# Row sums of the squares: four transposes and two small GpSimd additions in place of four products with a column of ones

**Profile.** One profiled execution on the slowest core, in us unless ns is written; L12 is line 12 of the kernel. 1 busy time (PEld: TensorE's weight loads), 2 busy tenths in 40 slices (PEclk: granted clock), 3 DMA queues, 4 the chain that ended last, 5 costly groups with the idle time before them and its releaser, 6 DMA issues.

```text
span 1239.3 us, 19791 instructions
## 1 busy us (share of the span) xinstructions
PE 1159.7 (94%) x6433; PEld 721.3 (58%) x6466; DVE 1068.5 (86%) x1693; ACT 988.5 (80%) x1304; POOL 444.4 (36%) x684
## 2 busy tenths in 40 slices
PE   6499999999899999999999999999999999999874
PEld 2355666665556665666666555666656666655553
DVE  5898999999799998999989998899989999999642
ACT  4578888889878887888888888788978888898753
POOL 2202443433244341344343334434324443433222
PEclk9799999999999999999999999999999999999888
DMA  8010110111110111111011111011111101100000
GB/s 275 2 35 17 35 40 29 52 52 52 53 35 18 52 51 54 51 35 39 30 52 51 51 51 49 12 45 52 52 53 40 44 20 52 35 18 18 18 18 35
DMA packets 47091, 54.92 MB, mean 44 GB/s; under 512 B 3601, under 2 KB 38545, under 8 KB 46993
## 3 DMA queue, kind: packets, MB, share of 16 engines
q1 hardware_dynamic: 46992, 53.66, 14.2%
HBM read 36.88 MB, written 16.78 MB: 43 GB/s over the span
## 4 chain that ended last, share of the span: by engine, by line
PE 43%; issue 3%; DVE 2%; ACT 1%; POOL 1%; ACTq 0%; DVEq 0%; POOLq 0%
PE kvr_ps L284 12%; PE up_ps L339 5%; PE row_ps L355 5%; PE row_ps L359 4%; PE row_ps L357 4%; PE row_ps L305 4%; PE up_ps L337 4%; PE kvr_ps L315 2%; PE up_ps L294 1%; PE kvr_ps L324 1%; DVE e L692 0%; ACT u_hi L535 0%; ACT u L509 0%; DVE mixed L725 0%; DVE hist L664 0%
## 5 line engine op out<-in xcount | busy, mean ns | idle before, releaser
L284 PE MATMUL kvr_ps<-mixed,wkvr 128*128 128x512 f32 x768 | 352.3, 602 | 16.9 <-DVE mixed L725 10.0
L355 PE MATMUL row_ps<-w_hi,u_hi 128*128 128x257 f16 x1024 | 282.6, 276 | 6.9 <-DVE u_lo L737 6.2
L359 PE MATMUL row_ps<-w_hi,u_lo 128*128 128x257 f16 x1024 | 280.0, 273 | 0.0
L357 PE MATMUL row_ps<-w_lo,u_hi 128*128 128x256 f16 x1024 | 278.3, 272 | 0.0
L284 PEld LDWEIGHTS kvr_ps<-mixed,wkvr 128*128 128x128 f32 x768 | 142.2, 191 | 183.1 <-issue 164.3
L923 POOL TENSOR_TENSOR diff<-xT 128x1024 f32<-128x1024 f32 x32 | 60.6, 1895 | 463.3 <-DVE u_lo L737 442.6
L339 PE MATMUL up_ps<-hT_lo,w_tern 128*128 128x512 f16 x512 | 195.8, 382 | 7.1 <-DVE hT_lo L731 5.4
L509 ACT ACTIVATE u<-up_ps,b1f 128x512 f32<-128x512 f32 x256 | 168.4, 687 | 26.5 <-PE up_ps L339 24.7
L337 PE MATMUL up_ps<-hT_hi,w_tern 128*128 128x512 bf16 x479 | 183.1, 382 | 0.1
L737 DVE TENSOR_TENSOR u_lo<-u,u_hi 128x2048 f16<-128x2048 f32 x64 | 145.5, 2274 | 24.8 <-ACT u_hi L535 19.1
L305 PE MATMUL row_ps<-wo,rwkv 128*128 128x256 f32 x512 | 124.3, 399 | 28.4 <-DVE rwkv L708 18.2
(11 more groups left out here) (113 smaller groups left out, 1920.0 us busy)
## 6 DMA issues: line engine op xcount, KB each, us to landing
x_tok<-in_hidden SPq DMA_DIRECT2D x32, 512.0 KB, 3.5
out<-z_tok SPq DMA_DIRECT2D x32, 512.0 KB, 3.4
xT<-in_hidden_by_channel SPq DMA_DIRECT2D x48, 256.5 KB, 4.4
xT<-in_hidden_by_channel SPq DMA_DIRECT2D x16, 256.0 KB, 3.9
u<-in_L_ffn_w SPq DMA_DIRECT2D x1, 1024.0 KB, 8.5
usq<-in_L_ffn_w SPq DMA_DIRECT2D x1, 1024.0 KB, 11.5
wkvr<-in_L_attn_Wk SPq DMA_DIRECT2D x1, 256.0 KB, 2.9
wkvr<-in_L_attn_Wv SPq DMA_DIRECT2D x1, 256.0 KB, 3.5
```

The lines of the kernel that those rows point to most:

```text
L284: m = pe.matmul(kvr_ps[:, w, :], wkvr[:, w, c, h * P:(h + 1) * P], mixed[:, w, c, :], start=(c == 0), stop=(c == KC - 1))
L355: pe.matmul(row_ps[:, q % 2, 0:H + 1], u_hi[:, f, t], w2_hi[:, f, :], start=(f == 0), stop=False)
L357: pe.matmul(row_ps[:, q % 2, 0:H], u_hi[:, f, t], w2_lo[:, f, :], start=False, stop=False)
L359: m = pe.matmul(row_ps[:, q % 2, 0:H + 1], u_lo[:, f, t], w2_hi[:, f, :], start=False, stop=(f == FC - 1))
```

**Starting point.**

- median of 3 runs: 1232.39 us (1230.41 to 1239.07)
- profiled execution: 1241.11 us, its span 1239.3 us
- TensorE matmul busy: 1159.7 us, 94%
- TensorE weight load busy: 721.3 us, 58%
- VectorE busy: 1068.5 us, 86%
- ScalarE busy: 988.5 us, 80%
- GpSimd busy: 444.4 us, 36%
- mean granted TensorE clock: 0.977

**Computes.**

```python
def layer_norm(x, g, b):
    mu = jnp.mean(x, axis=-1, keepdims=True)
    var = jnp.mean(jnp.square(x - mu), axis=-1, keepdims=True)
    return (x - mu) * jax.lax.rsqrt(var + LN_EPS) * g + b
...
h = layer_norm(x, ln1_g, ln1_b)
h = jnp.einsum('bsd,hd->bsh', h, ternary_quant(w1)) + b1
h = jax.nn.gelu(h, approximate=False)
h = layer_norm(h, ln2_g, ln2_b)                      # 1024 values per token
out = jnp.einsum('bsh,dh->bsd', h, ternary_quant(w2)) + b2
```

**Patch.**

`sums` transposes the four 128x128 blocks of `sqrow` instead of multiplying them with a column of ones. The full PSUM bank is then written; ScalarE copies one column of each group of 32, sixteen values per partition instead of four. GpSimd adds the four partial sums of a token, in two additions, before the mean of the squares is taken; it issues eight small operations per tile where it issued six ahead of the last one.

```diff
-        sq_tok = sb("sq_tok", [P, Q])
+        sq_tok = sb("sq_tok", [P, Q, 4])
+        sq_pair = sb("sq_pair", [P, Q, 2])
...
                 for q in range(Q):
-                    m = pe.matmul(kvr_ps[:, SUM_BANK, q:q + 1], sqrow[:, q * P:(q + 1) * P], ones[:, 0:1],
-                                  start=True, stop=True)
+                    m = pe.transpose(kvr_ps[:, SUM_BANK, q * P:(q + 1) * P], sqrow[:, q * P:(q + 1) * P], ident[:])
                 m.then_inc(sums_ready, 1)
...
-                act.activation(sq_tok[:], kvr_ps[:, SUM_BANK, 0:Q], ACT.Copy, scale=1.0 / 32).then_inc(sums_done, 1)
+                groups = kvr_ps[:, SUM_BANK, :].rearrange("p (q g r) -> p q g r", q=Q, g=4)[:, :, :, 0]
+                act.activation(sq_tok[:], groups, ACT.Copy).then_inc(sums_done, 1)
...
-                s = 6 * i
+                s = 8 * i
                 settled(g)
                 g.tensor_scalar(rs2[:, 0, :], proj[:, :, H], 1.0 / F, 0.0, ALU.mult, ALU.add).then_inc(rs2_step, 1)
-                g.tensor_scalar(rs2[:, 1, :], sq_tok[:], 1.0 / F, 0.0, ALU.mult, ALU.add).then_inc(rs2_step, 1)
+                g.tensor_tensor(sq_pair[:], sq_tok[:, :, 0:2], sq_tok[:, :, 2:4], ALU.add).then_inc(rs2_step, 1)
                 g.wait_ge(rs2_step, s + 2)
+                g.tensor_tensor(rs2[:, 3, :], sq_pair[:, :, 0], sq_pair[:, :, 1], ALU.add).then_inc(rs2_step, 1)
                 g.tensor_tensor(rs2[:, 2, :], rs2[:, 0, :], rs2[:, 0, :], ALU.mult).then_inc(rs2_step, 1)
-                g.wait_ge(rs2_step, s + 3)
-                g.tensor_tensor(rs2[:, 3, :], rs2[:, 1, :], rs2[:, 2, :], ALU.subtract).then_inc(rs2_step, 1)
                 g.wait_ge(rs2_step, s + 4)
                 settled(g)
+                g.tensor_scalar(rs2[:, 1, :], rs2[:, 3, :], 1.0 / F, 0.0, ALU.mult, ALU.add).then_inc(rs2_step, 1)
+                g.wait_ge(rs2_step, s + 5)
+                g.tensor_tensor(rs2[:, 3, :], rs2[:, 1, :], rs2[:, 2, :], ALU.subtract).then_inc(rs2_step, 1)
+                g.wait_ge(rs2_step, s + 6)
+                settled(g)
                 g.tensor_scalar(rs2[:, 4, :], rs2[:, 3, :], 0.0, EPS, ALU.max, ALU.add).then_inc(rs2_step, 1)
-                g.wait_ge(rs2_step, s + 5)
+                g.wait_ge(rs2_step, s + 7)
                 g.tensor_tensor(rs2[:, 5, :], rs2[:, 4, :], nhalf[:, 0, :], ALU.pow).then_inc(rs2_step, 1)
-                g.wait_ge(rs2_step, s + 6)
+                g.wait_ge(rs2_step, s + 8)
```

**Outcome.** Change in run time: -0.76%.

| | before | after |
|---|---|---|
| median of 8 runs | 1233.74 us (1230.41 to 1239.70) | 1226.45 us (1224.82 to 1228.37) |
| profiled execution | 1241.11 us, span 1239.3 us | 1228.37 us, span 1226.6 us |
| TensorE matmul busy | 1159.7 us | 1139.0 us |
| GpSimd busy | 444.4 us | 508.6 us |
| mean granted TensorE clock | 0.977 | 0.982 |

The ratio is 0.9924, with a 95% interval of 0.9900 to 0.9948: the kernel became 0.76% faster, some 7 us. The spread shrank too, from 9 us to under 4 us.

What follows compares the result with a forecast made beforehand. The prediction took a ring through TensorE's up and output products, VectorE's residual, the scans and ScalarE's copy to set the pace, unshortened by the change. Its terms summed to 0 to +1 us, giving 1232 us, within 1226 to 1237 us.

Steps and rivals of the forecast that it cites:

- Nothing in it gets shorter: Pace-setting ring (up product, output product, VectorE residual, scans, ScalarE copy of the sums): no part shortens; copy may add 0.01 to 0.02 us a tile.
- the sum is 0 to +1 us: Whole kernel: copy costs under 1 us in all; last tile sets GpSimd's 0.5 us against TensorE's 0.4 us saving.
- the sums aren't on the path: TensorE before the gate product: 0.4 us freed per tile becomes wait for ScalarE's copy, 0.65 us instead of 0.24.
- The way to the other side that was named: Gate product held by TensorE's own order, not the copy: all 13 us off, about 1219 us; over 1% faster: 0.07.
- A term that was mis-sized: GpSimd: GpSimd's chain per tile: about 0.5 us longer, ending near 586.5 instead of 586.04; on the path only in the last tile.

**Why the prediction was wrong.**

The prediction had no change at all (1232 us, 0 to +1 us); measured was 0.76% less, 1226.45 us. That this lies at the lower edge of the stated range of 1226 to 1237 us is luck: nothing in the sum leads down there.

**Main cause.** The gain is an instruction fetch that no longer happens at the end of TensorE's loop body. The loop has six rounds of four tiles, and so five ends; TensorE's instruction queue moved 56 packets of 16 KB before and 19 after. Before, TensorE stood idle 2.0 to 3.3 us at four of the five loop ends of the profiled run, and its granted clock then fell from 2.4 to 1.2 GHz for 3.4 us each time. A step with such an idle took 39.7 to 40.9 us; after the change the steps over all five ends take 36.2 to 36.5, in all 15.5 us less in the profiled runs. The profiled run of the kernel before, at 1241.11 us, is well above its median of 1233.74 us. The medians are 7.3 us apart, and the change costs 1.6 us at the end (below): by this estimate, the 8.9 us are two steps of that kind, each 3.5 to 4.7 us longer than one of 36.2. The unchanged kernel with only 176 instructions without work put ahead of its loop, into waits, took 1224.92 us, against 1227.14 us for the changed kernel on the same chip. The changed kernel with 90 such instructions ahead of its loop took 1240.97 us, above the kernel before (ratio 1.0049), with 65 packets and an idle at all five ends. With eight of them behind every four transposes, which gives back the old number and places of the instructions, it took 1235.82 us (ratio 0.9987).

The Trainium skill, "Runtime: NRT & Kernel Launch", section "Instruction fetch mechanics", has the rule for this: instructions are fetched ahead in blocks of 16 KiB, and "A taken branch whose target isn't in the current 2-page window forces a DMA fetch of the target page before execution can continue". The trace agrees that the fetches are packets of 16 KB and that the wait stands at the branch. It doesn't agree with a window of two pages for TensorE: a body of 1657 instructions was repeated five times with no packet. The page also gives TensorE a memory of 2048 instructions in blocks of 256. By these figures, as an estimate, a body of 1657 or 1689 touches seven or eight of eight blocks, which would make it a matter of place.

**Step that failed: "Nothing in it gets shorter", and so "the sum is 0 to +1 us".** It was worked out for one ordinary step and taken as good for all 32. For the ordinary step it held: 35.7 us before and after. The five steps over loop ends were never looked at, though the waits of the kernel before listed 10.2 us of TensorE idle ahead of the output product in four pieces of up to 3.3 us, with no releaser. Four waits of that size needed a cause, and the change alters the number of that engine's instructions.

**What held: the sums aren't on the path.** TensorE was predicted to wait 0.65 us instead of 0.24 for the ScalarE copy of the sums; it waits 0.75. The freed time was put at 0.4 us per tile and is 0.41 (0.91 to 0.50). With eight added instructions behind the transposes, which cost TensorE 0.92 us, TensorE no longer waited for the copy, and the ordinary step still took 35.7 us. The copy of sixteen strided values takes 0.18 us where that of four took 0.17.

**The way to the other side that was named was not the one that happened.** It was a gate product held by TensorE's own order, with all 13 us coming off. The time moved that way, but the unchanged products at a better place reached 1224.92 us, so it isn't this mechanism.

**A term that was mis-sized: GpSimd.** Its chain was to grow by 0.5 us per tile and to lie on the path only in the last tile. It grew by 2.5: from 2.99 us (583.05 to 586.04) to 5.50 (576.09 to 581.59) in the step compared, and the medians of the 32 tiles are 3.0 and 5.5. The two additions account for little of it: of the operations that stayed, one went from 0.24 to 1.29 us and the power from 1.03 to 1.96. The first of them starts 0.03 us after an operation of VectorE on 128x1024 values and ends 0.11 us after it:

```profile
577.72 1.21 DVE L700 SCALAR_TENSOR_TENSOR e<-dlt,e 128x1024 f32<-128x1024 f32 x1
577.75 1.29 POOL L968 TENSOR_SCALAR rs<-rs 128x4 f32<-128x4 f32 x1 [0.20 <-POOL rs L965]
```

In ordinary steps that costs nothing, because VectorE wants the result 13 us later. But in the last tile but one VectorE's wait for the result grew from 0.27 to 1.84 us. There the same operation started with one of VectorE's and took as long:

```profile
1195.14 2.40 POOL L968 TENSOR_SCALAR rs<-rs 128x4 f32<-128x4 f32 x1 [0.20 <-POOL rs L965]
1195.14 2.29 DVE L738 TENSOR_TENSOR u_lo<-u,u_hi 128x2048 f16<-128x2048 f32 x1 [1.52 <-ACT u_hi L536]
```

The distance from these sums to the last ones grew by the same 1.57 us, from 16.76 to 18.33 us; from there to the end it is 18.6 and 18.8 us. That is most of the 2 us by which the changed kernel stays above the unchanged one at a good place, whose distance is 16.76 us too. No run put GpSimd's chain back alone, and none separates the meeting with VectorE from the two additions.

**Open.** The number and place of the instructions don't settle which loop ends are missed: with the changed sums and the old number and place one of five was missed in the profiled run, and in the kernel before four of five. The times of the kernel before, 1229.1 to 1245.7 us in the runs beside the experiments, fit a varying number of misses of some 4 us each, but the misses of unprofiled runs can't be counted. Why the place matters in exactly these steps wasn't measured either; only five combinations of number and place were tried.

**What to carry to other kernels.**

Where a kernel has a loop in hardware, compare the steps over its ends with the ordinary ones, and look at the packets of the instruction queue: here, adding or removing instructions on the engine with the long body moved the time by about a per cent, whatever those instructions did. Before a small gain or loss is put down to an edit, run the old kernel with the same shift of its instructions, hidden in a wait. A wait of the critical engine for "issue" that comes back once per round of the loop is a cost to be explained, not noise.

**What the runs showed of the hardware.**

- TensorE repeated a body of 1657 instructions five times with no instruction packet. With 90 more instructions ahead of the same body there were 65 packets instead of 19, and a wait at all five loop ends.
- An idle of TensorE of 2.0 to 3.3 us at a loop end was followed, in the kernel before, by 3.4 us at 1.2 GHz each time; the record shows the fall after the idle had ended. With all five ends missed in the changed kernel (90 instructions ahead of its loop), only the first two had such a fall: their steps took 39.8 and 39.9 us, the other three 37.8 to 38.6, and a step without a miss 36.2.
- The kernels with repeated fetches spread over 8 to 17 us (1237.77 to 1245.72 in 10 runs, 1229.1 to 1245.7 in 38), those without over 2.5 to 3.6 us (1222.68 to 1225.15 in 4 runs, 1224.82 to 1228.37 in 8).
- A semaphore raised by TensorE with no other work took about 0.14 us in a row of 180 (25.4 us), and 0.12 us in rows of eight (0.92 us).
- A GpSimd operation on 128x4 values took 0.24 us in one place of the order and 1.29 us (up to 2.40) in another, where it ended 0.11 us after the VectorE operation beside which it ran.
